# Weighing the values for two query steps in one visit of TensorE

**Profiler page.** How to read it: one execution, slowest core, us unless ns; L and a number is a source line. 1 busy time by engine, 2 the same in 40 slices (tenths; PEclk the granted TensorE clock), 3 DMA queues, 4 the chain that set the end, 5 groups by cost and what they waited for, 6 DMA issues and landing times.

```text
span 1050.1 us, 17855 instructions
## 1 busy us (share of the span) xinstructions
PE 1003.1 (96%) x6042; PEld 752.1 (72%) x6042; DVE 598.8 (57%) x1603; ACT 484.8 (46%) x1270; POOL 182.9 (17%) x209
## 2 busy tenths in 40 slices
PE   8998999999999998989899999989999999999998
PEld 6465545656456564556667698878898889889997
DVE  5696647765578655776544467344424442444565
ACT  1576565755556565457852231234424442442221
POOL 3231201211012110120000001011111111112342
PEclk9999999999999999999999999999999999999999
DMA  9686424444352443425410031652444424523564
GB/s 240 101 160 103 61 51 61 61 61 111 70 82 42 63 110 49 76 37 124 140 54 22 20 111 41 202 183 83 145 159 162 153 78 156 163 70 121 165 193 154
DMA packets 69130, 111.23 MB, mean 106 GB/s; under 512 B 6144, under 2 KB 30720, under 8 KB 69056
## 3 DMA queue, kind: packets, MB, share of 16 engines
q1 hardware_dynamic: 62592, 91.13, 36.2%
q0 software_dynamic: 5600, 18.35, 5.9%
q10 hardware_dynamic: 864, 0.79, 0.5%
HBM read 59.66 MB, written 25.43 MB: 81 GB/s over the span
## 4 chain that ended last, share of the span: by engine, by line
PE 79%; DVE 10%; DMA 4%; issue 3%; ACT 2%; POOL 1%; DVEq 0%; SPq 0%; ACTq 0%; POOLq 0%
PE ps L1223 21%; PE ps L1233 11%; PE ps L995 9%; PE ps L1042 6%; PE ps L1139 5%; PE ps L1081 5%; PE ps L1015 4%; PE ps L1029 3%; PE ps L1065 3%; DVE gu_lo L1531 2%; PE ps L943 2%; DMA ks<-rope_a 2%; DMA routed_x<-xn_d,table_cur 2%; PE ps L1241 2%; PE ps L1101 1%
## 5 line engine op out<-in xcount | busy, mean ns | idle before, releaser
L1382 DVE CUSTOM_DVE_ANT_0 probs<-ps,mask 128x128 f32<-128x128 f32 (+3 forms) x256 | 123.6, 487 | 96.5 <-PE ps L1029 70.5
L764 ACT COPY probsT<-ps 128x128 f32<-128x128 f32 (+3 forms) x256 | 108.4, 423 | 130.0 <-PE ps L1042 128.0
L756 ACT ACTIVATE probs<-probs,nb 128x128 f32<-128x128 f32 (+3 forms) x256 | 146.0, 570 | 20.9 <-DVE nb L1387 20.5
L1029 PE MATMUL ps<-ks,qs 96*128 96x256 f32 (+2 forms) x256 | 145.2, 571 | 8.4 <-DMA ks<-rope_a 4.3
L995 PE MATMUL ps<-xnT,wqk 128*128 128x512 f32 (+1 forms) x272 | 125.1, 576 | 2.9 <-ACT xnT L744 1.4
L1042 PE MATMUL ps<-ident,probs 128*128 128x128 f32 x640 | 115.8, 279 | 5.0 <-ACT probs L756 4.8
L858 ACT ACTIVATE sg<-ps 128x352 f32<-128x352 f32 x69 | 32.0, 463 | 174.6 <-PE ps L1223 174.5
L1042 PEld LDWEIGHTS ps<-ident,probs 128*128 128x128 f32 x640 | 77.3, 141 | 39.7 <-issue 27.7
L1663 DVE TENSOR_TENSOR hidden<-sg,ps 128x352 f32<-128x352 f32 x69 | 35.8, 519 | 120.3 <-ACT sg L858 120.3
L1233 PE MATMUL ps<-d_hi,h_hi 128*128 128x512 f32 (+1 forms) x207 | 87.0, 420 | 1.3 <-DVE h_lo L1667 1.3
L654 POOL TENSOR_TENSOR rope_a<-rope_a,sin_sb 128x512 f32<-128x512 f32 (+1 forms) x34 | 41.2, 1211 | 265.1 <-DVE rope_a L1364 265.0
(11 more groups left out here) (165 smaller groups left out, 1937.0 us busy)
## 6 DMA issues: line engine op xcount, KB each, us to landing
gu_raw<-in_we SPq DMA_DIRECT2D x10, 1408.0 KB, 6.9
y_d<-y_sb SPq DMA_DIRECT2D x37, 256.0 KB, 2.4
shared_x<-xT_d SPq DMA_DIRECT2D x32, 256.0 KB, 2.7
qs<-rope_b SPq DMA_DIRECT2D x30, 256.0 KB, 5.3
ks<-rope_b SPq DMA_DIRECT2D x30, 256.0 KB, 5.3
d_raw<-in_we SPq DMA_DIRECT2D x10, 512.0 KB, 7.8
xn_d<-xn SPq DMA_DIRECT2D x4, 1024.0 KB, 4.4
xT_d<-xn_xT SPq DMA_DIRECT2D x16, 256.0 KB, 3.4
```

The costliest lines, as they stand in the source:

```text
L756: nc.scalar.activation(pr, pr, ACT.Exp, bias=nb[:, n % 2, h:h + 1], scale=SCALE, accum_out=sums[:, n % 2, h:h + 1]).then_inc(exp_done, 1)
L764: nc.scalar.copy(probsT[n % 2][:, h, 0:w], ps[:, T_BANK + h % 2, 0:w]).then_inc(pT_done, 1)
L1029: nc.tensor.matmul(ps[:, S_BANK + h % 2, 0:w], stacks[G % 2][0][:, h, i * P:(i + 1) * P], stacks[G % 2][1][:, h, 0:w], start=True, stop=Tr ...
L1382: nc.vector.tensor_tensor_reduce(probs[n % TT][:, h, 0:w], ps[:, S_BANK + h % 2, 0:w], mask[:, TOKENS - w:], 1.0, LOWEST, ALU.add, ALU.max ...
```

**Old kernel.**

- time, median of 3 runs (lowest to highest): 1054.64 us (1051.37 to 1055.19)
- the profiled execution: time, span: 1051.95 us, 1050.1 us
- TensorE busy: 1003.1 us (96%)
- VectorE busy: 598.8 us (57%)
- ScalarE busy: 484.8 us (46%)
- TensorE on the chain that ended last: 79% of the span
- granted clock of TensorE: 0.992
- copy of turned probabilities on ScalarE (L764): 256, mean 423 ns
- exponential on ScalarE (L756): 256, mean 570 ns
- wait of `weigh` (L1065) for the products of the group before (L1408): 1.6 us, once

**Reference program.**

```python
x = x + causal_attention_with_rope(layernorm(x)) @ w_proj.T      # softmax(q k^T / sqrt(32)) v
h = layernorm(x); query, key = ctx @ Wq.T + bq, ctx @ Wk.T + bk
x = x + einsum('bln,bmn->blm', h, softmax(query @ key^T))
h = layernorm(x)
x = x + shared_ffn(h) + sum_over_top2_of_8_experts(p_e * ffn_e(h))   # silu(gate) * up, then down
```

**Change tried.**

`weigh` is called only at the first head of every second step, and then for two steps, the earlier one first. It stands at the end of the place, behind the other work, and the turn of that place comes behind it. The second context projection and its copy come one place earlier, a part of one values tile one place later, and the key projection of the last group (15), with the VectorE work on it, up to one place later.

```diff
-WEIGH_HEAD = 1
-VALUES = ((-5, -5, -3, -3), (8, 9, 10, 10), (11, 12, 12, 14), (24, 24, 25, 26))
+VALUES = ((-5, -5, -3, -3), (9, 9, 10, 10), (11, 12, 12, 14), (24, 24, 25, 26))
-OWN_KEYS = {1: (3, 7, 7, 7), 2: (0, 2, 3, 3), 3: (-1, 1, 3, 3), 4: (48, 49, 51, 51), 15: (2, 2, 4, 4)}
-OWN_RAW = {1: (5, 8), 2: (0, 5), 3: (0, 7), 4: (49, 55), 15: (1, 4)}
-OWN_SUM = {1: (7, 10), 2: (3, 8), 3: (3, 9), 4: (51, 57), 15: (3, 6)}
+OWN_KEYS = {1: (3, 7, 7, 7), 2: (0, 2, 3, 3), 3: (-1, 1, 3, 3), 4: (48, 49, 51, 51), 15: (3, 3, 4, 5)}
+OWN_RAW = {1: (5, 8), 2: (0, 5), 3: (0, 7), 4: (49, 55), 15: (1, 5)}
+OWN_SUM = {1: (7, 10), 2: (3, 8), 3: (3, 9), 4: (51, 57), 15: (3, 7)}
 CROSS = dict(
-    context=(2, 9), context_copy=(7, 10),
+    context=(2, 8), context_copy=(7, 9),
...
                 r, h = divmod(place, GH)
                 if r < ALL_STEPS:
                     scores(r, h)
-                n = step_at(place, WEIGH_LAG)
-                if n is not None and h == WEIGH_HEAD:
-                    weigh(n)
                 if h == 0:
                     for n in turned_inverses(r):
                         turn_inverse(n, r - TURN_LAG)
-                n = step_at(place, TURN_LAG)
-                if n is not None:
-                    turn_probs(n, h)
+                ready = step_at(place, WEIGH_LAG)
+                weighs = h == 0 and ready is not None and ready % 2 == 1
+                turned = step_at(place, TURN_LAG)
+                if turned is not None and not weighs:
+                    turn_probs(turned, h)
...
                 cross(place)
+                if weighs:
+                    weigh(ready - 1)
+                    weigh(ready)
+                    if turned is not None:
+                        turn_probs(turned, h)
```

**Effect.** Change in run time: -1.3%.

The changed kernel takes 1038.63 us (median; 1036.87 to 1043.14) against 1053.81 us before, measured once more; the ratio is 0.9871, 95% interval 0.9847 to 0.9895. By the ratio that is 13.6 us less (the two medians differ by 15.2 us); 1049 us was forecast.

A forecast was written before the change was run, and what follows sets the result against it. The prediction took TensorE, busy for 96% of the span, to bound the attention part, where the change acts. Its terms summed as 1054.6 - 9 - 1.6 + 5 = about 1049 us, range 1042 to 1055 us.

The forecast's parts named there:

- the first mechanism: Attention part on TensorE: 32 visits of 64 merged away, each saving the 0.28 us fixed price, 9 us less.
- the shifted places of context and keys should be worth nothing: Attention part: moving the context projection and the last group's keys was claimed to change the time by nothing.
- The price of the narrow tiles, 0.28 us a visit: TensorE at each visit: going to the 32-column tiles and back costs a fixed 0.28 us beyond 0.66 us of streaming.
- 32 x 0.28 = 9 us less: TensorE's path in the attention part: 32 of 64 visits merged away, 0.28 us each, 9 us less.
- 0.3 us on about half the visits, 5 us in all: New TensorE wait at visits for ScalarE's copy of the same step's last turn: 5 us more in all.
- The wait for the products of the group before, 1.6 us, should also go: TensorE's wait for products of the group before was claimed to vanish with the change, 1.6 us less.

**Why the prediction was wrong, and where it was right.**

The measured time, 1038.6 us, lies below the range of 1042 to 1055 us. The direction was right, and so was the price at the first mechanism, the merged visits; a whole second part was missing.

- **The step that failed: "the shifted places of context and keys should be worth nothing", with the values tile not priced at all.** With these shifts alone, and every visit where it had been, the kernel took 1047.5 us beside 1053.1 us, a ratio of 0.9934 (0.9911 to 0.9956), or 7 us. The merged visits alone gave 4.5 us (1048.4 us, ratio 0.9957, 0.9940 to 0.9974). These intervals overlap, but in the second batch, where no stretch of halved clock disturbs the traces, the shifts gave 3.0 us and the merging 1.5 us. The shifts are the main cause of the missed size. The shifts removed waits that stood openly on TensorE, the engine that sets the end: 4.8 us in three for an exponential, 3.1 us in three for a rope product in front of the values, and 1.3 us for a rope product in front of the last group's keys (of 1.6 us behind it, for scaled tokens, 1.2 us stayed). They brought two new waits of 1.3 us. The prediction gave TensorE's idle time as one sum, some 47 us, and did not ask which of its waits stood at the places that the diff moves.
- **The cause of the 4.8 us was not visible from its own row.** The row named the exponential; the cause was a copy at the head of ScalarE's order that waited for a context projection two places later, 8.14 us without work on ScalarE. With both copies moved behind a projection left at its old place, the wait was gone as well.
- **The price of the narrow tiles, 0.28 us a visit: right.** With a turn put between two merged visits, so that all work stayed and only the way to the 32-column tiles and back was doubled, the way from the visit to the next scores took 2.06 us instead of 1.75 us, 0.31 us more, at 29 visits alike.
- **"32 x 0.28 = 9 us less": half of it came out.** Merged alone the visits gave 4.5 us. In the second batch eight visits fewer should give 2.2 us and gave 1.5 us: there the third head's turn waits for the inverse and ScalarE's copies come later. In the first batch they lost some 1.8 us at full clock (89.7 and 89.9 us with visits as before, 91.6 to 91.8 us with merged ones): two scores wait 2.0 us there, and four turns wait 1.1 us for the inverse. A stretch of halved clock in the first batch of before hides that loss, so that the two traces look equal there.
- **"0.3 us on about half the visits, 5 us in all", for the last copy: wrong in place.** At the visits TensorE's weight loads wait 0.4 us in two cases for turned probabilities, against 3.5 us in six before. The new wait lies two places further on, 2.7 us in ten, for the copy of the inverse, which ScalarE had in its order behind a turn that the change delays. With that copy put first, the kernel took 1035.4 us, beside 1040.2 us without it on the same chip. With the 2.0 us before two scores of the first batch the new waits come to 4.7 us, near the 5 us by luck.
- **"The wait for the products of the group before, 1.6 us, should also go": the row went, the time did not.** In before TensorE waited 1.58 us behind the last scores for these products; after the change it waits 1.58 us at the same spot, before a turn, for a copy of turned probabilities, and with the visits merged alone it does so too.

So 9 us of saved tile changes and 1.6 us of a wait that would go, less 5 us of new wait, came to 5.6 us, near the measured 4.5 us of the merging, but in part by luck: the price of 0.28 us behind the first term held, the 1.6 us did not come, and the waits that make up the 5 us are others than the one forecast. The 7 us of the shifts stood nowhere in the sum.

**What to carry to other kernels.**

Price each moved line of a schedule table for itself: look up the waits of the bounding engine at the old and the new place before calling a shift neutral, and follow a wait to the instruction at the head of the releaser's order, not only to the one that the row names. When a wait's row goes, look at the same spot for another of the same length. A change of tile shape on TensorE costs some 0.3 us there and back here, so work in a rare shape is worth gathering; but gathering delays what stands behind it, and the order of the engine that serves it has to be changed along with it.

**What the runs showed of the hardware that was not expected.**

A wait of nearly the same length was followed by a halved clock in one run and not in another. In the kernel before TensorE waited 2.65 us for keys until 89.9 us, and from 90.6 to 94.0 us its granted clock was 0.50, the lower of its two levels, 1.2 GHz; with the last group's keys shifted alone, a change that acts much later, it waited 2.66 us at the same place and the clock stayed at 1.00. First the kernel before, then that run (timeline; then stretches with PE, PEld, DVE, ACT, POOL busy, PEclk, DMA share, GB/s):

```profile
89.93 0.39 PE L1029 MATMUL ps<-ks,qs 96*128 96x256 f32 x1 [2.65 <-DMA ks<-rope_a]
...
91.00:94.00 3.00, 3.00 (x5) 1.01 (x3) 0.20 (x1) 0.99 (x4) 0.00 (x0) 0.50 0.11 39
```

```profile
91.14 0.39 PE L1029 MATMUL ps<-ks,qs 96*128 96x256 f32 x1 [2.66 <-DMA ks<-rope_a]
...
92.00:95.00 3.00, 3.00 (x18) 1.39 (x16) 1.09 (x8) 1.75 (x6) 0.00 (x0) 1.00 0.18 66
```

In those 3 us TensorE ran 5 matmuls and 18, though not the same ones. With the inverse copied first, a wait of 1.96 us at the same place was followed by the halved clock as well, from 92.8 us; in five runs with merged visits the wait was 1.55 to 1.58 us and the clock stayed. Such stretches go with much of the scatter of one kernel: in each kernel run here the longer executions are mostly those with the lower mean clock; with merged visits alone the span was 1042.3 us at a mean clock of 0.998 and 1050.5 us at 0.990. What decides when the clock falls was not tried.
